# Wider entries for the expert lists in DRAM (64 bytes in place of 8), in a fused scan and mixture-of-experts kernel on eight cores

### What does this kernel compute?

```
xn = layernorm(x)
# scan branch
u, v  = split(xn @ in_proj.T)
delta = softplus(u @ delta_proj.T)
h     = exp(delta * A) * h + delta * conv(u) * B      # per token, 1024 channels x 16 states
y     = sum_n h * c * silu(v)
# feed-forward branch
shared = swiglu(xn @ w_shared_in) @ w_shared_out
top_val, top_idx = top_k(softmax(xn @ w_gate), 2)
hid    = swiglu(xn @ w1_shared)
routed = sum over the token's 2 experts e of  top_val_e * (hid @ w2[e])
out = x + y + shared + routed
```

### What does the change do?

An entry of the lists becomes 16 float32 numbers wide, 64 bytes. Weight and token number stand first, the other 14 are zeros. The initial list, the scatters and the gather of the list rows all move the wider entries, so a list row is 8 KB in place of 1 KB. `gw` grows with them, and to keep its size in bounds it has one buffer in place of two: step 14 of chunk c now waits for the scatters of chunk c - 1. DVE clears `gw` once in its setup (one more instruction), and POOL's first scatter waits for that. The 71 gathered rows fill all of `xtok`'s 8 KB per partition; the two transposes read every 16th number. Every engine issues the same instructions in the same order as before, save that one memset.

```diff
+LENT = 16
-    lst = np.zeros((LROWS, 128, 2), f)
+    lst = np.zeros((LROWS, 128, LENT), f)
     lst[:, :, 1] = NTOK + p[None, :]
...
-    lst_h = dint("lst", [LROWS * 128, 2], F32)
+    lst_h = dint("lst", [LROWS * 128, LENT], F32)
...
-        gw = T("gw", [128, 2, 2, 4, 2], F32)
+        gw = T("gw", [128, 2, 4, LENT], F32)
...
-        ent = xtok[:, 0, 640:896]
+        ent = xtok[:].rearrange("p a b -> p (a b)")
...
                     v.memset(ones[:], 1.0).then_inc(S.dv_set, 1)
+                    v.memset(gw[:], 0.0).then_inc(S.dv_set, 1)
...
                     elif s == 14:
                         v.wait_ge(S.dv_g, G_POS[(c, 13)])
-                        if c >= 2:
-                            v.wait_ge(scs[par], 128 * (c // 2))
-                        ins = v.reciprocal(gw[:, par, 0, :, 0], gs[:])
+                        if c >= 1:
+                            v.wait_ge(scs[1 - par], 128 * ((c + 1) // 2))
+                        ins = v.reciprocal(gw[:, 0, :, 0], gs[:])
...
                             if c == 0:
+                                g.wait_ge(S.dv_set, 7)
                                 g.wait_ge(S.s_lst, 16)
                             g.indirect_dma_start(lst_h[:, :], off(pidx[:, c % 2, k, i:i + 1]),
-                                                 gw[:, c % 2, k, i, :], None).then_inc(scs[c % 2], 16)
+                                                 gw[:, k, i, :], None).then_inc(scs[c % 2], 16)
...
                             t.wait_ge(S.s_ent, 16)
-                            pairs = ent[0:NB, :].rearrange("b (p k) -> b k p", k=2)
+                            pairs = ent[0:NB, :].rearrange("b (p k) -> b k p", k=LENT)
```

More of the change, by code:

```diff
@@ L612, in build @@
     kset_h, kper_h, ktab_h = din("kset", [128, NSET]), din("kper", [128, NPER]), din("ktab", [128, NTAB])
-    lst0_h, zero_h = din("lst0", [LROWS, 128, 2]), din("zero", [128, D])
+    lst0_h, zero_h = din("lst0", [LROWS, 128, LENT]), din("zero", [128, D])
     out_h = nc.dram_tensor("out", [NTOK + 128, D], F32, kind="ExternalOutput").ap()
@@ L1120, in gate_step @@
                         v.wait_ge(S.dv_g, G_POS[(c, 13)])
-                        if c >= 2:
-                            v.wait_ge(scs[par], 128 * (c // 2))
-                        ins = v.reciprocal(gw[:, par, 0, :, 0], gs[:])
+                        if c >= 1:
+                            v.wait_ge(scs[1 - par], 128 * ((c + 1) // 2))
+                        ins = v.reciprocal(gw[:, 0, :, 0], gs[:])
                     elif s == 15:
                         v.wait_ge(S.dv_g, G_POS[(c, 14)])
-                        ins = v.tensor_tensor(gw[:, par, 1, :, 0], gx[:, 32:36], gw[:, par, 0, :, 0],
+                        ins = v.tensor_tensor(gw[:, 1, :, 0], gx[:, 32:36], gw[:, 0, :, 0],
                                               ALU.mult)
@@ L1129, in gate_step @@
                         tk = kper[:, P_TK + 4 * c:P_TK + 4 * c + 4]
-                        ins = v.tensor_copy(gw[:, par, :, :, 1],
+                        ins = v.tensor_copy(gw[:, :, :, 1],
                                             tk.unsqueeze(1).broadcast_to([128, 2, 4]))
```

### What did one profiled run look like?

How to read it: one execution, slowest core, us unless ns; L and a number is a source line. 1 busy time by engine, 2 the same in 40 slices (tenths; PEclk the granted TensorE clock), 3 DMA queues, 4 the chain that set the end, 5 groups by cost and what they waited for, 6 DMA issues and landing times.

```text
span 2342.5 us, 36659 instructions; the slowest of 8 cores (2300.2 to 2342.5 us)
## 1 busy us (share of the span) xinstructions
PE 1629.6 (70%) x8273; PEld 710.8 (30%) x8410; DVE 1597.9 (68%) x1855; ACT 1210.6 (52%) x2008; POOL 1708.6 (73%) x1569
## 2 busy tenths in 40 slices
PE   4336387795788578877679746976787777656675
PEld 2112132332243223332234212422333333222232
DVE  2159379895999599979598877867786768560000
ACT  3245265553656375547356634765567656442332
POOL 3367467684877487768578666989888989885686
PEclk9758699897999789999799868998999889768898
DMA  7898995888697868674957556776876678636887
GB/s 183 81 145 181 96 190 161 184 135 142 165 232 157 117 170 262 175 132 137 181 172 119 149 97 156 207 149 150 196 205 154 147 173 239 143 76 96 169 122 135
DMA packets 183570, 367.69 MB, mean 157 GB/s; under 512 B 29518, under 2 KB 47054, under 8 KB 182176
## 3 DMA queue, kind: packets, MB, share of 16 engines
q1 hardware_dynamic: 118432, 238.77, 40.1%
q0 software_dynamic: 53024, 112.94, 30.8%
q10 hardware_dynamic: 11904, 13.63, 2.5%
HBM read 436.22 MB, written 116.99 MB: 236 GB/s over the span
## 4 chain that ended last, share of the span: by engine, by line
DMA 29%; issue 20%; DVE 15%; POOL 15%; PE 10%; ACT 4%; SPq 3%; another core or an unknown queue 2%; DVEq 1%; POOLq 1%; ACTq 0%
POOL dbu L1356 10%; DVE h L1062 10%; DMA out<-xtok,xf 9%; DMA ost<-x 5%; PE pG L1517 5%; DMA ring<-wsb 5%; DMA out<-ost 3%; DMA dud<-du 3%; DMA w1s<-w2b,xf 1%; ACT pA L884 1%; SPq L841 1%; PE pG L1608 1%; DMA wsb<-wst 1%; POOL du L1403 1%
## 5 line engine op out<-in xcount | busy, mean ns | idle before, releaser
L1356 POOL TENSOR_TENSOR dbu<-rep,brep 128x512 bf16<-128x512 bf16 x1024 | 1189.5, 1250 | 335.4 <-DVE h L1062 302.6
L884 ACT ACTIVATE pA<-rep,acol 128x512 f32<-128x512 bf16 x1024 | 705.0, 690 | 791.4 <-DVE h L1062 765.8
L1062 DVE TENSOR_TENSOR_SCAN h<-pA,state,dbu 128x512 bf16<-128x512 f32 x768 | 948.1, 1267 | 176.6 <-POOL dbu L1356 167.7
L1517 PE MATMUL pG<-xnT,ring 128*128 128x512 bf16 x1536 | 393.9, 407 | 120.2 <-DMA ring<-wsb 93.7
L1647 PE MATMUL pG<-w1s,xn 128*128 128x512 bf16 x1091 | 298.6, 425 | 123.3 <-DMA w1s<-w2b,xf 78.0
L1062 DVE TENSOR_TENSOR_SCAN h<-pA,dbu 128x512 bf16<-128x512 f32 x256 | 302.5, 1206 | 53.8 <-POOL dbu L1356 52.1
L1510 PE MATMUL pY<-h,csel 128*32 128x512 bf16 x1024 | 109.2, 415 | 211.4 <-DVE h L1062 210.0
L1517 PEld LDWEIGHTS pG<-xnT,ring 128*128 128x128 bf16 x1536 | 150.2, 103 | 323.0 <-issue 189.3
L1647 PEld LDWEIGHTS pG<-w1s,xn 128*128 128x128 bf16 x1136 | 114.7, 106 | 280.5 <-issue 191.5
L895 ACT ACTIVATE tt<-pG 128x512 f32<-128x512 f32 x256 | 148.1, 581 | 83.0 <-PE pG L1523 48.3
L1025 ACT ACTIVATE xtok<-pG,xf 128x512 f32<-128x512 f32 x142 | 96.2, 678 | 146.0 <-PE pG L1647 127.8
(11 more groups left out here) (136 smaller groups left out, 1727.2 us busy)
## 6 DMA issues: line engine op xcount, KB each, us to landing
rep<-dud SPq DMA_DIRECT2D x256, 256.0 KB
ring<-wsb SPq DMA_DIRECT2D x256, 256.0 KB
brep<-bd SPq DMA_DIRECT2D x64, 512.0 KB
xtok<-x SPq DMA_DIRECT2D x32, 512.0 KB
w2b<-w POOLq DMA_DIRECT2D x32, 512.0 KB
ost<-x SPq DMA_DIRECT2D x40, 256.0 KB, 8.2
out<-ost SPq DMA_DIRECT2D x40, 256.0 KB, 5.4
dud<-du SPq DMA_DIRECT2D x64, 128.0 KB
```

Of the source, the lines that this page charges most:

```text
L884: sc.activation(pA[:, k % R_DA, :], rep[:, rr % R_REP, 0, :], AF.Exp, scale=acol[:, col:col + 1]).then_inc(S.s_exp, 1)
L1062: v.tensor_tensor_scan(h[:, k % R_H, :], pA[:, k % R_DA, :], dbu[:, k % R_DB, :], 0.0 if c % 4 == 0 else state[:, si:si + 1], ALU.mult, AL ...
L1356: g.tensor_tensor(dbu[:, k % R_DB, :], rep[:, rr % R_REP, 1, :], brep[:, n % 2, ng, :], ALU.mult).then_inc(S.s_dbu, 1)
L1517: ins = t.matmul(bank, lhs[:, 128 * kc:128 * (kc + 1)], xnT[:, c % 2, :, kc, :], start=(kc == 0), stop=(kc == 7))
```

### How fast was the old version?

| | us |
|---|---|
| median of 3 executions (2328.76 to 2340.15) | 2330.68 |
| the profiled execution's own time | 2344.13 |
| its span on the slowest core (core 0) | 2342.5 |
| spans of the 8 cores in it | 2300.2 to 2342.5 |
| busy: PE, DVE, ACT, POOL | 1629.6, 1597.9, 1210.6, 1708.6 |
| first scan step | 118.1 |
| last scan step | 2097.0 |

### Faster or slower?

Change in run time: -6.5%.

| | us |
|---|---|
| before, median of 4 executions (2324.07 to 2340.15) | 2329.72 |
| changed, median of 4 executions (2170.72 to 2188.39) | 2180.17 |
| ratio, with its 95% interval | 0.9352 (0.9291 to 0.9413) |
| profiled execution of the change, span of core 3 | 2186.5 |

The change takes 149.6 us off; 136 were forecast. The chips used further down differ by up to 3% in the time of the kernel before, so experiments are compared by their ratio to it, measured beside them on the same chip. In some executions the cores of one die are granted a lower clock and the time is some per cent longer; the ratios leave these executions out, the medians in us do not.

A forecast was written before the change was run, and what follows sets the result against it. Scan steps were taken as bound by DVE, slowed by DMA waits beside the 8-byte list scatters; 137 us returned less 1 us cost gives 136, so 2330.7 - 136 = 2195 us, range 2150 to 2310.

The forecast's parts named there:

- The bound and its place: Scan steps: DVE bounds undisturbed stretches; slow stretches stand where list scatters are, with 28 to 49 us DVE idleness each.
- Rival 4: Scan stretches are slow for another reason, POOL's weight conversions; 2334 us, chance 0.12 counted together with rival 1.
- The large term: DMA waits in start and scan stretches beside list scatters: 182.7 us, three quarters returning, 137 us; bounds 91 and 183.
- Does 64 bytes cure it?: List scatters: 64-byte entries, each writing its own place whole, no two sharing one, were taken to return all 137 us.
- Rival 1: List scatters: width doesn't matter, small writes stay slow below some larger size; 2334 us, chance 0.12 with rival 4.
- rival 2: List scatters: partial cure, 128 small writes a scatter still handled at half the disturbance; 2263 us, chance 0.15.
- The gather of the lists: Before the transposes: 71 rows of 8 KB land in 15 to 25 us, covered by 31.2 us, cost zero.
- rival 3: Lists' gather, served by few DMA engines, takes 78 us and holds PE at the transposes; 34 us lost, 2368, chance 0.07.
- The first fill: Initial list write in the start grows from 264 KB to 2.16 MB: about 20 us to land, cost 1 us, at most 10.
- The single buffer of gw: DVE's step 14 waits for the previous chunk's scatters; 52 us of room against a 15.3 us slow scatter, cost zero.

The follow-up runs named there:

- e6: Kernel before without its 64 list scatters and the waits on them, expert tiles working on dummy rows: 2157.99 us, ratio 0.9331 to the kernel before.
- e3: Changed kernel with 32-byte list entries in place of 64: 2168.49 us, ratio 0.9255 to the kernel before.
- e4: Changed kernel, entries still 64 bytes apart, but each scatter writes only the first 8 bytes: 2186.05 us, ratio 0.9325 to the kernel before.
- e7: Changed kernel with the lists' gather over 80 rows in place of 71: 2174.76 us, ratio 0.9429 to the kernel before.
- e1: Changed kernel with entries 8 bytes wide again, keeping the single gw buffer, memset and later wait: ratio 0.9998 to the kernel before.
- e9: Changed kernel with 8-byte writes standing 32 bytes apart: 2195.15 us, ratio 0.9287 to the kernel before.
- e11: Changed kernel with 32-byte entries and the 71-row gather, in a later five-round set: 2180.65 us, ratio 0.9200 to the kernel before.
- e5: Packed 8-byte entries with positions permuted inside each list row of 128, index instructions added on DVE: 2243.95 us, ratio 0.9709 to the kernel before.

### Why was the prediction right, and where it was off?

- **The bound and its place.** The waits behind the list scatters were the loss, and their removal the gain: with no scatter at all (e6), or with undisturbed ones (e3, e4, e7), the stretches of 77 us fall to between 53 and 58 on the slowest cores. Rival 4 is gone with e1, where the layout alone brings the loss back.
- **The large term**, 182.7 us of waits of which three quarters were taken, 137. By stretches of the two profiles: start 17.2 (118.1 to 100.9), then 37.1, 17.4, 19.3, 11.8 (120.6 to 108.8), 22.3, 16.5 (62.3 to 45.8), 9.9, and -4.1 for the last: 147 us together. The two profiles differ by 156.0: the other scan steps gave another 21, and the tail on this core took 12 more (257.8 for 245.5; on the other die it took 241.1 to 249.3, as before the change). The size was right, not its spread, and there is luck in the size: three quarters were a choice between the half and the whole and came out of no row. The first chunk in the scan gave all of its wait back; the argument that its bytes would hold it at 79 us was wrong, since 213 GB/s went through. The second and third gave 17 and 19 of 29 and 27. For this there are two reasons that weren't foreseen: PE came up behind DVE on cores 2 and 3, and on the other cores a wait of 4.6 to 7.0 us for a load of x stayed in the second (e6, above).
- **"Does 64 bytes cure it?"** Yes, by the first half of the reason given (no two writes share a place). The second half, that an entry writes its place whole, does not matter at 64 bytes (e4); at 32 it may, as 8-byte writes there stay some 15 us behind (e9 against e11). And 64 bytes weren't needed: 32 do (e3). Rival 1 (2334 us) and rival 2 (2263 us) fell with the measured 2180 and the short stretches.
- **The gather of the lists** is the step that missed. It was to land in 15 to 25 us, by the row of a load of the same size, at no cost. It landed after 34.5. The mechanism named in rival 3, few engines for 71 rows, is there, but not its place: PE was not held at the transposes, it waited for ring pieces that were late beside the gather. It costs 13 us in that stretch (71.0 to 57.6 in e7). Asking only whether the gather itself was covered left out whom it would slow.
- **The first fill** landed in 25.3 us for the 20 taken, and made the weight load 9 us later. The first scan step stands at 95.3 us with a 2.1 MB fill (e7) and at 95.7 with one of half the size (e3): no cost, as taken.
- **The single buffer of gw** was costed at zero, and e1, which has it without the wide entries, measures 0.9998.

What stays open: whether the unit that writes must not share is 32 bytes or 64 (e9 has most of the gain of e11, but not all), whether the density of the writes adds something of its own beside the sharing (e5 regains only half), and what in the path to DRAM holds the rest of the traffic back. The runs show the condition and the price, not the part at fault.

### What carries over to other kernels?

When many small DMA writes go out together, count how many fall into the same 64 bytes of DRAM (in these runs 32 were enough where each entry filled them). Here it was the distance between them, not their width, that counted. Look for the damage in other transfers, as a high DMA share with few GB/s and loads that land late, since the writes themselves carry no bytes worth mention and their own queue may not show it. And before a transfer is costed at nothing because its waiter is late, ask over how many DMA engines it spreads, and which transfers run beside it.

### What did the runs show of the hardware that wasn't expected?

- 64 scatters of 1 KB each, eight entries to 64 bytes, cost 150 us on all eight cores; at 16 bytes apart 0.0281/0.0745, or 38%, of the loss is left (ratios 0.9536 and 0.9255), at 32 bytes apart, each written whole, nothing that the total can tell.
- Packed entries in another order lose half as much (0.9709 against 1, with 0.9385 as the floor on that chip), of which an estimated 15 us are the added index instructions.
- An indirect gather of 71 rows of 8 KB lands in 34.5 us, its packets nearly one behind another, one of 80 rows in 8.2 with some ten at once, and a 256 KB load beside the first takes 28.5 us.
- Without the scatters DVE's wait for a load of x at steps 192 to 224 is at most 1.6 us on seven of eight cores; with 64-byte places it is 4.3 to 6.4 us.
